# Un-normalised rows with a destination column, results scattered per expert block, and a subtraction on VectorE

### What does this kernel compute?

```python
def _rmsnorm(x, w, eps=EPS):
    return x * jax.lax.rsqrt(jnp.mean(x * x, axis=-1, keepdims=True) + eps) * w
...
def _moe(x_flat, Wr, Wg, Wu, Wd):
    logits = x_flat @ Wr.T
    top_logits, top_idx = jax.lax.top_k(logits, TOP_K)
    probs = jax.nn.softmax(top_logits, axis=-1)
    cw = jnp.zeros((T, NUM_EXPERTS), x_flat.dtype)
    cw = cw.at[jnp.arange(T)[:, None], top_idx].add(probs)
    hg = jnp.einsum('eih,th->eti', Wg, x_flat)
    hu = jnp.einsum('eih,th->eti', Wu, x_flat)
    y = jnp.einsum('ehi,eti->eth', Wd, silu(hg) * hu)
    return jnp.einsum('eth,te->th', y, cw)
...
xn = _rmsnorm(x, w_ln2)
moe_out = _moe(xn.reshape(-1, hid), Wr, Wg, Wu, Wd).reshape(b, s, hid)
return residual + moe_out
```

### What does the change do?

Rows go to the experts un-normalised, with two more columns: the row's place in a new DRAM table `results` and its first choice. Each block squares its rows on ScalarE, GpSimd computes the root and the 128 destinations, and the root scales the SiLU's input and the product. GpSimd scatters each block's results to `results`, where the two results of a row lie side by side, and eight direct loads bring them back. The root over whole tiles moves behind the scatters and is used for the logits' difference alone. Routing turns the un-normalised rows. At the start, the context's low part is subtracted on VectorE, between the first statistics and the first normalisation, and no longer on GpSimd.

```diff
...
         ac_l = act_r[:, 2048:4096].rearrange("p (h t n) -> p h t n", h=2, t=NT)
 
         mask_u8 = reg_e[:, 0:256].bitcast(U8)
-        x1 = reg_a[:, 0:2048].rearrange("p (t d) -> p t d", t=NT)
-        attn_raw = reg_a[:, 2048:4096]
+        x1_rows = reg_a[:, 0:NT * RW].rearrange("p (t d) -> p t d", t=NT)
+        x1 = x1_rows[:, :, 0:DM]
+        attn_raw = reg_a[:, NT * RW:NT * RW + 2048]
         xl = qT[:, :].rearrange("p (k n) -> p k n", k=KC)
         W = [reg_c[:, 0:3072], reg_c[:, 3072:6144], reg_d[:, 0:3072], reg_e[:, 0:3072]]
-        xg = [reg_d[:, 3072 + DM * i:3072 + DM * (i + 1)] for i in range(4)]
+        xg = [reg_d[:, 3072 + RW * i:3072 + RW * (i + 1)] for i in range(4)]
         xgT = [reg_e[:, 3072 + DM * i:3072 + DM * (i + 1)] for i in range(4)]
         silu_buf = ctxT[:, :].rearrange("p (s n) -> p s n", s=2)
         prod_buf = ctx_tok[:, :, :].rearrange("p t c -> p (t c)").rearrange("p (s n) -> p s n", s=2)
         actT = kT[:, 0:1024].rearrange("p (s n) -> p s n", s=2)
         y_out = kT[:, 1024:2048].rearrange("p (s n) -> p s n", s=4)
-        y0 = reg_a[:, 2048:4096].rearrange("p (t d) -> p t d", t=NT)
-        y1 = reg_b[:, :].rearrange("p (t d) -> p t d", t=NT)
-        zeros = reg_e[:, 2048:2048 + DM]
+        y_two = [r[:, 2 * DM * t:2 * DM * (t + 1)] for r in (attn_raw, reg_b) for t in range(NT // 2)]
+        zeros = reg_e[:, 2048:2048 + RW]
         nb = norm_buf
 
         qT2 = qT[:, :].rearrange("p (k n) -> p k n", k=KC)
...
         aw_h = aw[:, :, 0, :].rearrange("p w (k n) -> p w k n", k=KC)
         aw_l = aw[:, :, 1, :].rearrange("p w (k n) -> p w k n", k=KC)
 
-        rows = nc.dram_tensor("rows", (SLOTS, DM), F32).ap()
+        rows = nc.dram_tensor("rows", (SLOTS, RW), F32).ap()
+        results = nc.dram_tensor("results", (OWN + 2 * NB * SQ, DM), F32).ap()
 
         psum = [ctx.enter_context(nc.psum_tensor(f"bank{i}", [P, BANK], F32)) for i in range(8)]
         Y = psum[0:4]
...
                                  a["gu"][bass.ds(e, 1)].rearrange("e p n -> (e p) n")).then_inc(ld_w[i % 4], 16)
                     sp.dma_start(W[i % 4][:, 2048:3072],
                                  a["dn"][bass.ds(e, 1)].rearrange("e p n -> (e p) n")).then_inc(ld_w[i % 4], 16)
-                k = i - 4
-                sp.wait_ge(S["y_out"], k + 1)
-                store_y(k)
-            for k in range(BLOCKS - 4, BLOCKS):
-                sp.wait_ge(S["y_out"], k + 1)
-                store_y(k)
+            for k in range(4):
+                sp.wait_ge(sent[k], 16 * turns[k])
+            for t in range(NT):
+                sp.dma_start(y_two[t], results[OWN + 2 * P * t:OWN + 2 * P * (t + 1), :].rearrange("(p j) d -> p (j d)", j=2)
+                             ).then_inc(ld_xg[t // 2], 16)
             ov = a["out"].rearrange("(t p) d -> p t d", p=P)
             for g in range(NT // 2):
                 sp.wait_ge(S["out_ready"], g + 1)
...
                 for hf in halves:
                     for k in range(KC):
                         for t in range(4):
-                            pe.wait_ge(S["normed"], 8 * norm + 4 * hf + t + 1)
+                            if norm < 4:
+                                pe.wait_ge(S["normed"], 8 * norm + 4 * hf + t + 1)
+                            else:
+                                pe.wait_ge(S["x2"], 4 * hf + t + 1)
+                            src = nb if norm < 4 else x1
                             ins = pe.transpose(banks[2 * hf + k][:, P * t:P * (t + 1)],
-                                               nb[:, 4 * hf + t, P * k:P * (k + 1)], ident[:, :])
+                                               src[:, 4 * hf + t, P * k:P * (k + 1)], ident[:, :])
                         ins.then_inc(S["xT_mm"], 1)
 
             pe.wait_ge(ld["ident"], 16)
...
 
             def attend(L, n, banks):
 
+                if L is L0 and step_is(n, 0):
+                    pe.wait_ge(ld["ctx_tok"], 16)
                 pe.wait_ge(L["pt_a"], n.count(1, 1))
                 for j in range(4):
                     for b in range(2):
...
 
             pe.wait_ge(S["xT_low"], 2)
             pe.wait_ge(S["ctx_low"], 1)
-            pe.wait_ge(ld["ctx_tok"], 16)
             all_units(step0)
 
 
...
                 act.wait_ge(S["xT_mm"], 4 * 4 + 2 * hf + 1)
                 copy(xT_half(xl, 0, hf), Y[2 * hf][:, :], w_ln[:, 1, 0:1]).then_inc(S["xl"], 1)
 
-            def rms_normed(hf):
-
-                act.wait_ge(S["rstd"], 2 * 4 + hf + 1)
-                for t in range(4 * hf, 4 * hf + 4):
-                    copy(nb[:, t, :], x1[:, t, :], rstd[:, t:t + 1]).then_inc(S["normed"], 1)
-
             for t in range(NT + 1):
                 if t < NT:
                     act.wait_ge(S["pt2_mm"], t + 1)
...
                     square(t - 2)
                 if t == NT - 2:
                     x_out(0)
-                if t == NT - 3:
-                    rms_normed(0)
 
             square(NT - 1)
 
 
-            rms_normed(1)
             x_out(1)
-            act.wait_ge(S["slot"], 3)
+            act.wait_ge(S["slot"], 4)
             act.activation(tiny[:, 1, :], tiny[:, 0, :], ACT.Exp).then_inc(S["top_exp"], 1)
 
             def silu(i):
                 act.wait_ge(S["gu_mm"], 2 * i + 1)
                 if i >= 2:
                     act.wait_ge(S["prod"], i - 1)
-                act.activation(silu_buf[:, i % 2, :], Y[i % 2][:, :], ACT.Silu).then_inc(S["silu"], 1)
+                act.wait_ge(S["xg_rstd"], i + 1)
+                act.activation(silu_buf[:, i % 2, :], Y[i % 2][:, :], ACT.Silu,
+                               scale=row_rstd[:, i % 4:i % 4 + 1]).then_inc(S["silu"], 1)
+
+            def row_square(i):
+                act.wait_ge(ld_xg[i % 4], 16 * (i // 4 + 1))
+                act.activation(pt2[1][:, DM * (i % 4):DM * (i % 4 + 1)], xg[i % 4][:, 0:DM], ACT.Square,
+                               accum_out=row_sq[:, i % 4:i % 4 + 1]).then_inc(S["xg_sq"], 1)
 
             def turned(i):
                 act.wait_ge(S["at_mm"], i + 1)
...
                     act.wait_ge(S["y_mm"], i - 1)
                 copy(actT[:, i % 2, :], R[1][:, :]).then_inc(S["at"], 1)
 
+            row_square(0)
             for i in range(BLOCKS + 1):
+                if i + 1 < BLOCKS:
+                    row_square(i + 1)
                 if i < BLOCKS:
                     silu(i)
                 if i >= 1:
...
                     link(ins)
                 return go
 
-            norm_in(0, lambda hf: dve.wait_ge(ld[f"x{hf}"], 16))
+            def x_in(hf):
+
+                if hf == 1:
+                    dve.wait_ge(S["ctx_high"], 1)
+                    dve.tensor_tensor(ctxT_l, ctxT[:, :], f(ctxT_h), ALU.subtract).then_inc(S["ctx_low"], 1)
+                dve.wait_ge(ld[f"x{hf}"], 16)
+
+            norm_in(0, x_in)
             dve.wait_ge(ld["gqk"], 16)
             dve.tensor_tensor(gqk[:, :], gq_gk[:, 0:1], gq_gk[:, 1:2], ALU.mult).then_inc(S["gqk"], 1)
 
...
                     ins = dve.max_index(top8_at[:, t, :], top8[:, t, :], logits[:, t, :])
                 link(ins)
                 link(dve.tensor_copy(top_at[:, s, :], top8_at[:, s, 0:2]))
+                dve.tensor_copy(x1_rows[:, s, DM + 1:RW], top_at[:, s, 0:1])
                 n = 2 * GROUP
                 dve.tensor_tensor(mine[:, g, :, :], iota8[:, :].unsqueeze(1).broadcast_to([P, n, NE]),
                                        top_at[:, s, :].rearrange("p t j -> p (t j)").unsqueeze(2).broadcast_to([P, n, NE]),
...
             x_out(1)
             top_two(1)
             slots(1)
-            dve.tensor_tensor(tiny[:, 0, :], top8[:, :, 1], top8[:, :, 0], ALU.subtract).then_inc(S["slot"], 1)
+            link(dve.tensor_tensor(tiny[:, 0, :], top8[:, :, 1], top8[:, :, 0], ALU.subtract))
 
 
             dve.wait_ge(S["route_mm"], 5)
...
             link(dve.tensor_copy(extra_row[:, :], extra_k))
             link(dve.tensor_scalar(extra_e, extra_e, float(NE - 1), None, ALU.min))
             dve.tensor_copy(extra_we[:, :], extra_e).then_inc(S["slot"], 1)
+            dve.wait_ge(S["rstd"], 2 * 4 + 2)
+            dve.tensor_tensor(tiny[:, 0, :], tiny[:, 0, :], rstd[:, :], ALU.mult).then_inc(S["slot"], 1)
 
             def share():
 
...
                 link(dve.tensor_tensor(tiny[:, 4, :], tiny[:, 1, :], tiny[:, 3, :], ALU.mult))
 
             def residual(t):
-                if t == 0:
-                    for g in range(2):
-                        dve.wait_ge(scattered[g], 16 * 2 * GROUP)
                 dve.scalar_tensor_tensor(out=nb[:, t, :], in0=x1[:, t, :], scalar=tgates[:, 3:4], in1=x_res[:, t, :],
                                          op0=ALU.mult, op1=ALU.add)
 
...
                 dve.wait_ge(S["gu_mm"], 2 * i + 2)
                 if i >= 2:
                     dve.wait_ge(S["at_mm"], i - 1)
-                dve.tensor_tensor(prod_buf[:, i % 2, :], Y[2 + i % 2][:, :], silu_buf[:, i % 2, :],
```

(84 more changed lines are left out.)

### What does the profiler show before the change?

One profiled execution on the slowest core, in us unless ns is written; L12 is line 12 of the kernel. 1 busy time (PEld: TensorE's weight loads), 2 busy tenths in 40 slices (PEclk: granted clock), 3 DMA queues, 4 the chain that ended last, 5 costly groups with the idle time before them and its releaser, 6 DMA issues.

```text
span 705.4 us, 12321 instructions
## 1 busy us (share of the span) xinstructions
PE 602.9 (85%) x4823; PEld 485.6 (69%) x4823; DVE 366.6 (52%) x751; ACT 314.0 (45%) x640; POOL 242.8 (34%) x263
## 2 busy tenths in 40 slices
PE   1798999999999887999999879799734999999920
PEld 0687999999998875878888767366632666666610
DVE  5467677777767784545555566555431333222213
ACT  2588788787775363544444312434320222222100
POOL 4355555455443231242222255762072000000044
PEclk9999999999999999999999979899856999999975
DMA  9995000002000030000000000200232699999524
GB/s 330 380 367 201 3 1 2 1 1 99 39 1 2 0 130 21 2 1 1 0 0 1 1 1 0 90 1 1 113 149 68 223 308 318 320 318 317 192 62 132
DMA packets 31874, 74.05 MB, mean 105 GB/s; under 512 B 3536, under 2 KB 23248, under 8 KB 28112
## 3 DMA queue, kind: packets, MB, share of 16 engines
q1 hardware_dynamic: 28960, 68.10, 27.4%
q0 software_dynamic: 1536, 4.20, 1.9%
q10 hardware_dynamic: 1328, 1.05, 0.5%
HBM read 56.69 MB, written 16.65 MB: 104 GB/s over the span
## 4 chain that ended last, share of the span: by engine, by line
PE 69%; DVE 13%; POOL 8%; ACT 4%; issue 2%; DMA 2%; POOLq 0%; DVEq 0%; SPq 0%; ACTq 0%
PE bank L846 11%; PE bank L420 10%; PE bank L421 8%; PE bank L422 8%; PE bank L866 6%; PE bank L452 5%; POOL rnorm L1628 3%; PE bank L488 3%; PE bank L716 2%; PE bank L651 2%; DVE norm_buf L1280 2%; DVE sumsq L1276 2%; PE bank L809 2%; PE bank L430 1%; PE bank L856 1%
## 5 line engine op out<-in xcount | busy, mean ns | idle before, releaser
L1604 POOL TENSOR_TENSOR probs<-probs,srec 128x512 f32<-128x512 f32 x32 | 33.5, 1046 | 102.2 <-DVE srec L1369 72.3
L1280 DVE TENSOR_TENSOR norm_buf<-norm_buf,rnorm 128x512 f32<-128x512 f32 x64 | 42.7, 688 | 48.8 <-POOL rnorm L1628 48.8
L1158 ACT ACTIVATE ctxT<-bank 128x512 f32<-128x512 f32 x23 | 13.8, 598 | 115.7 <-PE bank L846 115.7
L1249 DVE TENSOR_TENSOR act_r<-bank,act_r 128x512 fp32r<-128x512 f32 x64 | 41.0, 683 | 42.8 <-ACT act_r L895 42.6
L420 PE MATMUL bank<-w_r,act_r 128*128 128x256 f32 x192 | 58.4, 304 | 3.8 <-POOL w_r L1610 3.4
L1628 POOL TENSOR_TENSOR rnorm<-sumsq_eps,neg_half 128x4 f32<-128x4 f32 (+1 forms) x48 | 58.8, 1225 | 3.8
L1748 POOL DMA_INDIRECT reg_a<-rows,slot x8 | 7.6, 953 | 146.4 <-DMA rows<-kT 144.2
L421 PE MATMUL bank<-w_r,act_r 128*128 128x256 f32 x192 | 54.0, 282 | 0.0
L422 PE MATMUL bank<-w_r,act_r 128*128 128x256 f32 x192 | 53.9, 281 | 0.0
L895 ACT ACTIVATE norm_buf<-bank 128x512 f32<-128x512 f32 x64 | 38.4, 600 | 28.3 <-PE bank L422 28.3
L895 ACT ACTIVATE qT<-bank 128x512 f32<-128x512 f32 x36 | 21.4, 599 | 64.8 <-PE bank L422 64.6
(11 more groups left out here) (247 smaller groups left out, 1682.6 us busy)
## 6 DMA issues: line engine op xcount, KB each, us to landing
reg_c<-in_gu SPq DMA_DIRECT2D x12, 1024.0 KB, 5.6
rows<-reg_e SPq DMA_DIRECT2D x1, 10240.0 KB, 33.2
reg_c<-in_dn SPq DMA_DIRECT2D x12, 512.0 KB, 6.3
reg_d<-in_gu SPq DMA_DIRECT2D x6, 1024.0 KB, 5.7
reg_e<-in_gu SPq DMA_DIRECT2D x5, 1024.0 KB, 5.8
reg_c<-in_wo SPq DMA_DIRECT2D x2, 2048.0 KB, 12.1
reg_d<-in_dn SPq DMA_DIRECT2D x6, 512.0 KB, 6.6
reg_d<-rows SPq DMA_DIRECT2D x23, 128.0 KB, 3.3
```

The source lines that it names most:

```text
L1249: dve.tensor_tensor(ac_l[:, :, t:t + 4, half].rearrange("p h t q -> p t h q"), bank[:, :].rearrange("p (t h q) -> p t h q", t=4, h=2), f(a ...
L1280: dve.tensor_tensor(raw[:, j, :, :], raw[:, j, :, :], rnorm[:, j, :].unsqueeze(2).broadcast_to([P, 4, HD]), ALU.mult).then_inc(L0["scaled" ...
```

### How long did it take before?

| | |
|---|---|
| measured, median of 3 (range) | 711.42 us (709.81 to 714.65) |
| profiled execution, its own time | 707.17 us |
| its span | 705.4 us |
| TensorE busy (PE) | 602.9 us, 85% |
| VectorE busy (DVE) | 366.6 us, 52% |
| ScalarE busy (ACT) | 314.0 us, 45% |
| GpSimd busy (POOL) | 242.8 us, 34% |
| the chain that ended last | PE 69%, DVE 13%, POOL 8%, ACT 4%, issue 2%, DMA 2% |
| moved in a slice of the expert loop | 317 to 320 GB/s in four of its slices |

### What was expected?

The prediction took GpSimd's gather issue to set the old end, GpSimd's scatters the entry and TensorE the expert loop. It summed 711.4 - 12 (end) - 3 (entry) - 1 (start) = 695 us, range 689 to 702.

### What happened to the run time?

New time over old: 0.9673, so faster.

| | before | after |
|---|---|---|
| median of the runs timed together (range, runs) | 712.64 us (709.81 to 714.65, 4) | 689.04 us (688.75 to 689.7, 4) |
| ratio, 95% interval | | 0.9673 (0.9635 to 0.9711) |
| profiled execution, its span | 707.17 us, 705.4 us | 688.91 us, 687.2 us |
| TensorE, GpSimd busy | 602.9, 242.8 us | 598.4, 289.6 us |

The change is worth 23.6 us. The two traces show only 18.2 us of it (705.4 - 687.2): the traced execution of before, at 707.17 us, is shorter than every timed one. The experiments look for the other 5 us as well.

The account below looks back on a forecast made before the run.

Parts of the forecast that it names:

- The end, 12 us forecast: Kernel end: sixteen gathers issued 1.26 us apart give way to one scatter and eight direct loads; about 12 us saved.
- 3.6 us for the last scatter: Kernel end: the last block's scatter was taken to last about as long as a gather, 3.6 us.
- 8.3 us for the loads: Kernel end: eight loads, 2 MB together, 6.6 us at 318 GB/s and perhaps 1.7 us until the first lands.
- 4.5 us for sums and store: Kernel end: last sums and output store after the loads, taken from the old trace (705.4 - 700.9 us).
- if VectorE's sums trailed: Kernel end: allowance of a microsecond more than 692.2 us should VectorE's sums lag.
- The entry to the experts, 3 us forecast: Expert entry: un-normalised rows let the first scatter start without the reciprocal root; about 3 us saved, scatters staying GpSimd-bound.
- The start, 0.5 to 1 us forecast: Kernel start: GpSimd's 2.34 us subtraction overlaps the first normalisation; on VectorE it fits the root wait, saving 0.5 to 1 us.
- The loop, no cost forecast: Expert loop: period 5.82 us, bound by TensorE; GpSimd's added work runs beside it.
- The estimate of 3.7 us of GpSimd a block: Expert loop: GpSimd gains two scale operations, three small ones and a scatter per block, estimated at 3.7 us.
- The case named for a slower kernel: Expert loop: GpSimd's chain above about 6.6 us per block feeds the SiLU late, giving about 716 us; slower by over 1%: 0.02.

### Why the forecast of 695 us held at the edge of its range

The measured 689.04 us lies 0.04 us above the lower end of the range, 689 to 702 us, and its four runs lie on both sides of that end (688.75 to 689.7 us). That it held is luck: one gain was not forecast at all, and one came out larger.

**Main cause.** The largest part of the gain is the end of the kernel: with the old end alone put back (direct stores into the slot table, and sixteen indirect gathers that GpSimd issues after the last block) the kernel took 700.83 us and not 689.04 us, 11.8 us of a gain of 23.6 us. GpSimd needs about 1.26 us from one indirect transfer to the next, so sixteen at the end, 128 KB each, cost 19 us. After the change one scatter a block runs beside the expert loop, and only the last is seen; SyncE issues its eight direct loads in 3.7 us. The Trainium skill, page "DMA: Bandwidth & Descriptors", section "SWDGE vs HWDGE vs iDMA", says that descriptors from SyncE's side are made in hardware with a faster setup than those that GpSimd computes in software; the trace agrees, with 0.47 us from one load to the next against 1.26 us, though these transfers also differ in being direct and indirect.

**The end, 12 us forecast: right in what goes away, and right in size partly by luck.** That the issue of the gathers on GpSimd sets the old end is what the run with the old end shows. For what stands in its place the sum was 3.6 us for the last scatter, 8.3 us for the loads, and 4.5 us for sums and store, 16.4 us, or 17.4 us if VectorE's sums trailed. The trace shows 16.7 us from the last copy to the end, but otherwise split: 2.8 us to the first load, 3.45 us to the first pair's landing, 7.9 us of sums almost back to back (676.74 to 684.60 us), and 2.6 us from there to the end. VectorE's sums bound the stretch, not the 2 MB of loads. The loads were put 4.9 us too high and sums and store 6.0 us too low (5.0 us with the microsecond for trailing sums), and the errors cancel.

**The entry to the experts, 3 us forecast: mis-sized, 5.2 us measured.** With normalised rows for the routing and the root ahead of the first scatter put back alone, the kernel took 694.25 us. The forecast counted the wait of the first scatter for the root, 2.8 us in its trace, and set the shortening on TensorE and ScalarE aside because the scatters are bound by GpSimd. That wait is in every trace: from the slots' last instruction to the first scatter it is 2.99 us in the first trace of before and 3.93 us in three others with the old entry, and 0.48 us in the four with the new one, so it is worth 2.5 to 3.45 us. What lies beyond it is open. In the first trace of before and with the old entry put back, fifteen instructions of TensorE ahead of the slots ran at a mean granted clock of 0.53 and 0.55, nearly all at 1.2 GHz, and took 3.60 us; after they took 1.90 us at 1.00, at 2.4 GHz. But in two further executions with the old entry they also took 1.90 us at 1.00, after the same wait of 1.20 us for ScalarE's copies. In those two the stretch from the last attention to the loop is 3.0 to 3.8 us longer than in the four traces with the new entry, near the forecast; in the two with the low clock it is 4.3 to 6.2 us longer. Why the clock fell in some executions and not in others was not found.

**The start, 0.5 to 1 us forecast: the step that failed.** It counted one of two edits there. The subtraction that moved to VectorE is worth nothing that can be measured: put back on GpSimd, the kernel took 689.27 us. The forecast did not count TensorE's wait for the context tokens, moved from ahead of the first projection to the first product that reads them. In the kernel before, that wait moved alone gave 706.26 us against 711.3 us, 5.0 us. The trace at hand could not show it: in that execution the load landed 18.2 us after its issue, just as TensorE was ready (first projection at 20.14 us), while in a second trace of the same kernel it landed after 22.0 us and TensorE stood idle for 3.70 us. The first is the exception, since in the seven other traces of this case the load landed after 20.8 to 22.0 us. The sign was there all the same: the traced execution took 707.17 us, less than every timed one (709.81 to 714.65 us). A wait that just ties in one execution can be a cost in the others. The load is issued from ScalarE's queue at 1.75 us, beside traffic of 351 GB/s in the first 24 us, with 93% of the DMA engines' time taken. The Trainium skill, page "DMA: Bandwidth & Descriptors", section "Issuing engines are not separate DMA queues", says that transfers of all issuing engines run interleaved on the same 16 DMA engines; the traces fit this but do not show why this load is the late one: the transposed context of the same size, issued 0.94 us earlier on the same queue, landed after 4.1 us, and 512 KB that SyncE issued later, at 2.40 us, after 7.9 us.

**The loop, no cost forecast: right.** The estimate of 3.7 us of GpSimd a block was high: GpSimd is busy 2.75 us a block (51.89 us of 110 us, at 5.82 us a block), and the period stays 5.81 us. The case named for a slower kernel, a GpSimd chain above 6.6 us, was far off.

**The sum.** 12 + 3 + 1 = 16 us were forecast from a median of 711.4 us. The parts measured are 11.8 (end), 5.2 (entry), 0.2 (subtraction) and 5.0 us (wait), together 22.2 us. Against them stand 711.3 - 689.04 = 22.3 us with the median of before in the last set of runs, and 23.6 us with that of the first. The agreement is closer than the parts are known: the median of before lay between 710.18 and 712.64 us in three sets of runs, and the kernel after was timed in the first alone. Of the 6 us between forecast and measurement, the wait that was not counted is the largest part, 5.0 us.

**Left open.** The kernel before varies by 7 to 9 us. The wait shifts its median but leaves most of the spread: moved alone, it leaves 5.3 us (704.03 to 709.35). What goes with the spread is the mean granted clock of the whole execution: of 13 executions of before timed together, the eight at 0.945 to 0.947 took 706.91 to 711.56 us, and the five at 0.937 to 0.943 took 712.4 to 715.89 us; with the wait moved, 704.03 us stand at 0.947 and 709.35 us at 0.938. The kernel with only the old end, and that with only the old entry, spread by 1.2 and 1.4 us in four runs each. In which stretch the clock is lost in the longer executions was not found. Put back alone in the new kernel, the wait cost 7.0 us and not 5.0: 4.7 us at the start, and 2.1 us between 217 and 276 us, where the granted clock was lower.

### What carries over to other kernels?

Count the indirect transfers that stand alone at the end or the entry, times their pitch on GpSimd, before their bytes; move them, one at a time, beside work that another engine bounds, and let direct transfers do the rest. Read every moved wait in a diff as an edit of its own, and put it just ahead of the first instruction that needs the data. When the traced execution is shorter than every timed one, look for a landing that just ties with its consumer. Take a second trace before a difference between two traces, of the granted clock above all, is put down to the change.

### What did the runs show of the hardware that was not expected?

- GpSimd and VectorE delayed each other at the start in both orders. Four VectorE normalisations of 128x256 took 3.32 us beside GpSimd's 2.34 us subtraction and 1.38 us without it; GpSimd's addition on 128x4 took 1.11 us beside VectorE's 1.19 us subtraction and 0.24 us without it. Which of the two engines subtracts moved the total by 0.2 us.
- The root on GpSimd costs 0.57 us for one column and 1.05 us for four columns of 128 rows.
- The same work 4.3 us later had a mean granted clock of 0.83 (245 to 260 us) where it had been 0.92 (241 to 256 us), and took longer.
- After the same wait of 1.2 us for ScalarE, the same fifteen instructions of TensorE ran at a mean granted clock of 0.53 and 0.55 in two executions and of 1.00 in two others: 3.60 and 1.90 us. In the mean over a whole execution, 0.936 to 0.947 goes with 707 to 717 us of one and the same kernel.
